# Eight y buffers in the expert stage, handed over four tiles late and behind the gather

## The chip, the cores and the metric

The kernel runs on one core of a Trainium2 chip. The time is that of one launch on the device in microseconds, the median of several runs. The profile is of one further execution, with its own time.

## The reference

x has 8 sequences of 256 tokens with 512 features. First comes gated attention over a context, then a gated mixture of experts: 32 experts, 8 for each token.

```python
x = x + jnp.tanh(g_xattn[0]) * _L0_xattn_ref(_layernorm(x, axis=-1), ctx_512, ctx_512)   # 32 heads of 16, 8 kv heads
x = x + jnp.tanh(g_ffn[0]) * _L0_ffn_ref(_layernorm(x, axis=-1), router_w, w_gate, w_up, w_down)

def _L0_ffn_ref(...):                       # 2048 tokens, H 512, E 32, K 8, I 192
    probs = jax.nn.softmax(x @ router_w.T)
    rw, sel = jax.lax.top_k(probs, K)
    rw = rw / jnp.sum(rw, axis=-1, keepdims=True)
    def body(acc, operand):                 # scan over the 32 experts
        e, wg, wu, wd = operand
        w_e = jnp.sum(jnp.where(sel == e, rw, 0), axis=-1)
        h = jax.nn.silu(x @ wg) * (x @ wu)
        return (acc + h @ wd * w_e[:, None], None)
```

## The kernel before

The kernel has two stages. In the first, up to about 465 us, it goes through the eight sequences: layer norm, attention, the sum `x1`, the second layer norm, the router, and for each token its eight experts. It stores three tables in device memory: `rows_d` (`expert_rows` in the profile: per token its normed features and its 32 expert weights), `acc_d` (`acc`: x1, into which the experts' results are added) and `places_d`, the token numbers sorted by expert.

The second stage is the one that matters here. Each expert's tokens are cut into tiles of 128 rows, at least three tiles an expert, 144 in all for these inputs. The engines work through the tiles in one order, each in its own loop, and hand over by semaphores:

- GpSimd gathers a tile's 128 rows of `rows_d` into one of four x buffers (L569, shown as `probs<-expert_rows`), and adds a finished tile's 128 result rows into `acc_d` (L572, `acc<-x_in`). Both are indirect DMAs that it issues. The four y buffers, out of which the adds go, lie in the memory of `x_in`.
- TensorE transposes x (L831), multiplies by the gate and up weights (L845, L849, L854, in three products of split numbers), transposes h (L837) and multiplies by the down weights (L870, L874). In iteration i it does the gate and up product of tile i+1, the transposes of h of tile i and of x of tile i+2, and the down product of tile i.
- ScalarE copies the transposed x (L1008), applies silu (L1012), copies the tile's token numbers into `add_idx` (L1025) and copies y out of PSUM into its buffer (L1027). It waits for `y_open` ahead of L1025, which says that the buffer may be overwritten.
- VectorE makes the low parts (L1398, L1417), copies the token numbers for a later gather into `gather_idx` (L1400), and forms h (L1406).
- SP loads each expert's weights (L412, L413; 1.15 MB) into one of two slots, as soon as ScalarE and VectorE have split the weights that lay there. The high part of an expert's down weights is taken out of its slot at the first tile of the expert before.

The line `pool.wait_ge(y_sent[(p + 2) % 4], ...)` ahead of the gather of position p of the loop waits until the add of tile i-2 has landed, and `sem_inc(y_open, 1)` then hands that buffer to tile i+2. The gather that follows is that of tile i+6. It needs the x buffer of tile i+2, which is free when that tile has been transposed (`xt_full`) and VectorE has taken its weight column (`wtok_ready`). Then GpSimd reads `opens` out of a list: 16 if tile i is the first of its expert, else 0. With 16 the add of tile i waits until the add of tile i-1 has landed, since rows of two experts can go to the same token, and adds that overlap in time would lose one of the two. Within an expert no token occurs twice, so its adds may overlap. Below, "start" is the first tile of an expert.

Of the kernel before, what the change touches and what calls it, by code (L numbers as in the profile page):

```python
# [14 lines left out]
P = 128  # L15
# [7 lines left out]
def flamingo_block(nc, x, ctx, g_xattn, g_ffn, router_w, w_gate, w_up, w_down, out):  # L23
# [25 lines left out]
    X_AHEAD = 6  # L49
    SLOT_BITS = SLOT.bit_length() - 1  # L50
# [3 lines left out]
    with ExitStack() as stack:  # L54
# [88 lines left out]
        LIST_SLOTS, QUADS = LIST_QUADS + 1, 60  # L143
# [3 lines left out]
        assert MAX_TILES // 4 <= QUADS and 4 * QUADS + 4 <= 2 * P  # L147
# [10 lines left out]
        add_idx = sb("add_idx", [P, 4], I32)  # L158
# [5 lines left out]
        y_ring = x_in_both  # L164
        y = [y_ring[:, i * D:(i + 1) * D] for i in range(4)]
# [54 lines left out]
        x_got = [sem(f"x_got{i}") for i in range(4)]; y_sent = [sem(f"y_sent{i}") for i in range(4)]  # L220
# [215 lines left out]
        def _(pool):  # L436
# [107 lines left out]
            for a in range(4):  # L544
                spare = slice(SPARE + a * P // 2, SPARE + (a + 1) * P // 2)
                pool.dma_start(acc_d[spare, :], zeros[0:P // 2, 0:D]).then_inc(y_sent[a], 16)
# [16 lines left out]
            for a in range(4):  # L563
                pool.wait_ge(y_sent[a], 16)
# [10 lines left out]
            pool.sem_inc(y_open, 2)  # L575
# [8 lines left out]
            quads = pool.value_load(lists[0:1, LIST_QUADS:LIST_QUADS + 1], min_val=1, max_val=MAX_TILES // 4)  # L584
            with pool.Fori(0, quads) as m:

                for p in range(4):
                    pool.wait_ge(y_sent[(p + 2) % 4], m * 16 + (16 if p < 2 else 32))
                    pool.sem_inc(y_open, 1)

                    pool.wait_ge(xt_full, m * 4 + (p + X_AHEAD - 3))
                    pool.wait_ge(wtok_ready, m * 4 + (p + X_AHEAD - 3))
                    hold(pool, pool_hold)
                    ahead = (p + X_AHEAD) % 4
                    gather(ahead, gather_idx[:, ahead:ahead + 1])

                    opens = pool.value_load(lists[0:1, bass.ds(m * 4 + (LIST_FIRST + p), 1)], min_val=0, max_val=16)  # L597
                    pool.wait_ge(y_free, m * 4 + (p + 3))

                    pool.wait_ge(y_sent[(p + 3) % 4], m * 16 + opens + (0 if p == 0 else 16))  # L600
                    hold(pool, pool_hold)
                    add_rows(p, add_idx[:, p:p + 1])
            for a in range(4):
                pool.wait_ge(y_sent[a], quads * 16 + 16)
# [858 lines left out]
```

## Time and profile before

| | |
|---|---|
| median of 3 runs | 1187.95 us (1184.19 to 1194.14) |
| the profiled execution | 1191.46 us |
| its span | 1189.8 us |
| TensorE busy | 987.9 us, 83% |
| VectorE, ScalarE, GpSimd busy | 732.2, 564.1, 591.7 us |
| first and last copy of y (ScalarE L1027) | 491.94 and 1157.06 us |
| stores of the output issued | from 1173.52 us |

The span is what the profile covers; the 1.7 us between it and the execution's time lie around it. Between the first and the last copy of y the 144 tiles go through; the 16 us behind the first store are the output's way out of `acc_d`.

### The profile page before, as it was taken

The numbers are of one execution on the slowest core, as the hardware profiler recorded it, in microseconds if no ns is written. First come the engines' busy times: TensorE is split into PE (matmuls) and PEld (weight loads), VectorE is DVE, ScalarE is ACT, GpSimd is POOL, SyncE is SP. The second block draws the span as 40 slices with busy tenths as digits, with TensorE's granted clock in tenths as the row PEclk, the third lists the DMA queues.
The fourth block names the chain that finished last, engine by engine and source line by source line (L and its number), as shares of the span: only waits on it lengthen the run. The fifth ranks groups of instructions, "written<-read, shape, count | busy, mean of one in ns | idle before, by whom it ended". The sixth has DMA issues, their size and how long they took to land.

```text
span 1189.8 us, 27473 instructions
## 1 busy us (share of the span) xinstructions
PE 987.9 (83%) x6188; PEld 810.3 (68%) x6189; DVE 732.2 (62%) x1832; ACT 564.1 (47%) x1249; POOL 591.7 (50%) x569
## 2 busy tenths in 40 slices
PE   4789887897887731899999998898999999899980
PEld 4567555565664421789878787787878888788870
DVE  7777776777777253476656665565655665566650
ACT  4578666575764510244434453343434443444430
POOL 5121262543534465455655565465555555556661
PEclk9799898898988955899989999999999999999995
DMA  3210201201011031577777878678776878677776
GB/s 105 70 46 16 80 23 58 76 3 57 21 38 40 19 110 55 138 171 172 162 170 171 197 156 195 137 167 183 150 190 146 197 161 188 146 159 159 133 127 194
DMA packets 62844, 142.38 MB, mean 120 GB/s; under 512 B 12080, under 2 KB 14640, under 8 KB 62672
## 3 DMA queue, kind: packets, MB, share of 16 engines
q0 software_dynamic: 37184, 80.67, 34.6%
q1 hardware_dynamic: 25616, 61.19, 16.5%
q8 instruction: 19, 0.31, 0.1%
q14 instruction: 25, 0.20, 0.1%
HBM read 93.49 MB, written 52.00 MB: 122 GB/s over the span
## 4 chain that ended last, share of the span: by engine, by line
DMA 25%; PE 16%; issue 10%; POOL 5%; POOLq 3%; ACT 1%; DVE 0%; DVEq 0%; ACTq 0%
DMA acc<-x_in,add_idx 20%; DMA probs<-expert_rows,gather_idx 5%; PE s_exp L870 3%; PE s_max L845 3%; PE s_max L849 3%; POOL acc L572 2%; PE s_max L854 2%; PE t_ps L831 2%; POOLq L597 2%; PE s_exp L874 2%; POOL places L518 2%; POOL probs L569 1%; PE o_ps L837 1%; PE tq_ps L822 0%; DMA probs<-expert_rows,tile_tokens 0%
## 5 line engine op out<-in xcount | busy, mean ns | idle before, releaser
L572 POOL DMA_INDIRECT acc<-x_in,add_idx x144 | 233.4, 1621 | 103.6 <-DMA acc<-x_in,add_idx 49.0
L569 POOL DMA_INDIRECT probs<-expert_rows,gather_idx x146 | 158.6, 1086 | 194.6 <-issue 159.1
L1398 DVE TENSOR_TENSOR xT_lo<-t_ps,xT_hi 128x512 fp32r<-128x512 f32 x146 | 100.8, 691 | 154.0 <-ACT xT_hi L1008 151.6
L1125 DVE TENSOR_REDUCE maxima<-s_max 128x2 f32<-128x512 f32 x240 | 156.0, 685 | 44.5 <-PE s_max L660 33.8
L932 ACT ACTIVATE probs<-s_exp 128x512 f32<-128x512 f32 x256 | 144.2, 608 | 64.0 <-PE s_exp L677 62.7
L870 PE MATMUL s_exp<-kT,hT_hi 96*128 x576 | 173.8, 424 | 0.0
L518 POOL DMA_INDIRECT places<-token_of_row,place x128 | 125.4, 980 | 49.0 <-issue 38.2
L1012 ACT ACTIVATE silu_g<-s_max (+1 forms) x145 | 48.1, 331 | 200.9 <-PE s_max L854 200.9
L854 PE MATMUL s_max<-qT,xT_lo 128*128 (+1 forms) x580 | 138.7, 361 | 0.0
L845 PE MATMUL s_max<-qT,xT_hi 128*128 (+1 forms) x580 | 131.7, 350 | 1.7 <-ACT xT_hi L1008 1.0
L677 PE MATMUL s_exp<-qT,kT 128*128 128x512 f32 x256 | 112.7, 490 | 23.5 <-DMA qT<-maxT 16.2
L831 PE MATMUL t_ps<-ident,probs 128*128 128x128 f32 x584 | 91.6, 280 | 45.0 <-DMA probs<-expert_rows,gather_idx 38.5
L849 PE MATMUL s_max<-qT,xT_hi 128*128 (+1 forms) x580 | 128.6, 344 | 0.1
L845 PEld LDWEIGHTS s_max<-qT,xT_hi 128*128 128x128 f32 x580 | 108.8, 196 | 18.9 <-issue 6.4
L660 PE MATMUL s_max<-kT,qT 128*128 128x256 f32 x448 | 97.2, 321 | 25.3 <-DVE maxima L1125 23.7
L831 PEld LDWEIGHTS t_ps<-ident,probs 128*128 128x128 f32 x584 | 70.9, 142 | 60.6 <-DMA probs<-expert_rows,gather_idx 49.5
L870 PEld LDWEIGHTS s_exp<-kT,hT_hi 96*128 96x128 f32 x576 | 100.0, 193 | 15.3 <-issue 0.7
L481 POOL TENSOR_TENSOR q_stage<-xn,q_stage 128x256 fp32r<-128x256 f32 x32 | 23.4, 732 | 174.4 <-ACT k_stage L916 174.3
L1008 ACT CAST xT_hi<-t_ps 128x512 fp32r<-128x512 f32 x146 | 85.0, 582 | 48.2 <-PE t_ps L831 41.8
L1406 DVE SCALAR_TENSOR_TENSOR h<-silu_g,w_tok,s_max (+1 forms) x145 | 82.8, 571 | 39.9 <-DVE gather_idx L1400 39.6
L849 PEld LDWEIGHTS s_max<-qT,xT_hi 128*128 128x128 f32 x580 | 106.4, 193 | 1.0 <-issue 0.6
L1415 DVE CAST hT_hi<-o_ps 96x256 fp32r<-96x256 f32 x144 | 59.9, 416 | 71.1 <-PE o_ps L837 71.1
(178 smaller groups left out, 1603.0 us busy)
## 6 DMA issues: line engine op xcount, KB each, us to landing
w_gu<-in_L_ffn_w_gate SPq DMA_DIRECT2D x32, 384.0 KB, 4.7
w_gu<-in_L_ffn_w_up SPq DMA_DIRECT2D x32, 384.0 KB, 6.1
w_dn<-in_L_ffn_w_down SPq DMA_DIRECT2D x32, 384.0 KB, 7.9
expert_rows<-rows_sb SPq DMA_DIRECT2D x8, 544.0 KB, 2.8
x_in<-in_x SPq DMA_DIRECT2D x8, 512.0 KB, 4.9
x_res<-in_x SPq DMA_DIRECT2D x8, 512.0 KB, 4.5
acc<-x SPq DMA_DIRECT2D x8, 512.0 KB, 3.2
out<-acc SPq DMA_DIRECT2D x8, 512.0 KB, 8.1
```

The source lines that it names most:

```text
L518: pool.indirect_dma_start(places_d, bass.IndirectOffsetOnAxis(place[q][:, at:at + 1].bitcast(U32), 0), token_of_row[q][:, c:c + 1], None). ...
L569: pool.indirect_dma_start(xg[slot], None, rows_d, bass.IndirectOffsetOnAxis(tokens.bitcast(U32), 0)).then_inc(x_got[slot], 16)
L572: pool.indirect_dma_start(acc_d, bass.IndirectOffsetOnAxis(tokens.bitcast(U32), 0), y[slot], None, compute_op=ALU.add).then_inc(y_sent[slo ...
L677: pe.matmul(s_exp[half], kT[q][:, j, half, c * P:(c + 1) * P], qT[q][:, 2 * j:2 * j + 2, :], start=True, stop=True).then_inc(sexp_full, 1)
L831: m = pe.transpose(xT_ps[:, c * P:(c + 1) * P], xg[slot][:, c * P:(c + 1) * P], ident[:, :])
L845: pe.matmul(gu_ps[p][:, 0:2 * I], xT_hi[:, c * P:(c + 1) * P], slot_of(gu_hi, c * 2 * I, off, 2 * I), start=(c == 0), stop=False)
L849: pe.matmul(gu_ps[p][:, 0:2 * I], xT_hi[:, c * P:(c + 1) * P], slot_of(gu_lo, c * 2 * I, off, 2 * I), start=False, stop=False)
L854: m = pe.matmul(gu_ps[p][:, 0:2 * I], xT_lo[:, c * P:(c + 1) * P], slot_of(gu_hi, c * 2 * I, off, 2 * I), start=False, stop=(c == DC - 1))
L870: pe.matmul(y_ps[p], hT_hi[:, c * P:(c + 1) * P], slot_of(w, c * D, off, D), start=(c == 0 and w is dn_hi), stop=False)
L932: act.activation(probs[j % 2][:, c, half * 2 * S:(half + 1) * 2 * S], s_exp[half], ACT.Exp, scale=SCORE_SCALE).then_inc(sexp_free, 1)
L1125: dve.tensor_reduce(maxima[:, c, 4 * j + 2 * i:4 * j + 2 * i + 2], banks[u % len(banks)][:, :].rearrange("p (a s) -> p a s", a=2), AX.X, A ...
L1398: dve.tensor_tensor(xT_lo[:, :], xT_ps[:, :], xT_hi[:, :].bitcast(F32), ALU.subtract).then_inc(xt_ready, 1)
```

## The change

The y buffers become eight instead of four. They move from the memory of `x_in` to that of `q_stage`, the stacks of queries, which is free in the second stage. GpSimd's loop covers eight tiles instead of four, and the last eight tiles are written out behind the loop, with gathers in the first four of them only. In each position the gather now comes first, and the hand-over of a y buffer behind it. The hand-over waits for the add of tile i-4 instead of i-2, and goes to tile i+4 instead of i+2. ScalarE's buffer number becomes `i & 7`. The number of tiles is rounded up to a multiple of eight instead of four. The zero fills of the spare rows of `acc_d` are eight smaller DMAs, one for each `y_sent`.

```diff
+    Y_RING, Y_AHEAD = 8, 4
...
-        add_idx = sb("add_idx", [P, 4], I32)
+        add_idx = sb("add_idx", [P, Y_RING], I32)
...
-        y_ring = x_in_both
-        y = [y_ring[:, i * D:(i + 1) * D] for i in range(4)]
+        y_ring = q_stage[:, :, :].rearrange("p c w -> p (c w)").bitcast(F32)
+        y = [y_ring[:, i * D:(i + 1) * D] for i in range(Y_RING)]
...
-            for a in range(4):
-                spare = slice(SPARE + a * P // 2, SPARE + (a + 1) * P // 2)
-                pool.dma_start(acc_d[spare, :], zeros[0:P // 2, 0:D]).then_inc(y_sent[a], 16)
+            spares = 2 * P // Y_RING
+            for a in range(Y_RING):
+                spare = slice(SPARE + a * spares, SPARE + (a + 1) * spares)
+                pool.dma_start(acc_d[spare, :], zeros[0:spares, 0:D]).then_inc(y_sent[a], 16)
...
-            pool.sem_inc(y_open, 2)
+            pool.sem_inc(y_open, Y_AHEAD)
...
-            quads = pool.value_load(lists[0:1, LIST_QUADS:LIST_QUADS + 1], min_val=1, max_val=MAX_TILES // 4)
-            with pool.Fori(0, quads) as m:
-
-                for p in range(4):
-                    pool.wait_ge(y_sent[(p + 2) % 4], m * 16 + (16 if p < 2 else 32))
+            last_oct = pool.value_load(lists[0:1, LIST_OCTS:LIST_OCTS + 1], min_val=1, max_val=MAX_TILES // 8 - 1)
+
+
+            def added(p, m):
+                return m * 16 + (32 if p >= 0 else 16)
+
+            def oct(m, gathers):
+                for p in range(8):
+                    if p < gathers:
+                        pool.wait_ge(xt_full, m * 8 + (p + X_AHEAD - 3))
+                        pool.wait_ge(wtok_ready, m * 8 + (p + X_AHEAD - 3))
+                        hold(pool, pool_hold)
+                        ahead = (p + X_AHEAD) % 4
+                        gather(ahead, gather_idx[:, ahead:ahead + 1])
+
+                    pool.wait_ge(y_sent[(p + Y_AHEAD) % 8], added(p + Y_AHEAD - 8, m))
                     pool.sem_inc(y_open, 1)
 
-                    pool.wait_ge(xt_full, m * 4 + (p + X_AHEAD - 3))
-                    pool.wait_ge(wtok_ready, m * 4 + (p + X_AHEAD - 3))
-                    hold(pool, pool_hold)
-                    ahead = (p + X_AHEAD) % 4
-                    gather(ahead, gather_idx[:, ahead:ahead + 1])
-
-                    opens = pool.value_load(lists[0:1, bass.ds(m * 4 + (LIST_FIRST + p), 1)], min_val=0, max_val=16)
-                    pool.wait_ge(y_free, m * 4 + (p + 3))
-
-                    pool.wait_ge(y_sent[(p + 3) % 4], m * 16 + opens + (0 if p == 0 else 16))
+                    opens = pool.value_load(lists[0:1, bass.ds(m * 8 + (LIST_FIRST + p), 1)], min_val=0, max_val=16)
+                    pool.wait_ge(y_free, m * 8 + (p + 3))
+
+                    pool.wait_ge(y_sent[(p - 1) % 8], m * 16 + opens + (0 if p == 0 else 16))
                     hold(pool, pool_hold)
                     add_rows(p, add_idx[:, p:p + 1])
-            for a in range(4):
-                pool.wait_ge(y_sent[a], quads * 16 + 16)
-                pool.wait_ge(x_got[a], quads * 16 + (32 if a < X_AHEAD - 4 else 16))
+
+            with pool.Fori(0, last_oct) as m:
+                oct(m, 8)
+            oct(last_oct, 4)
+            for a in range(Y_RING):
+                pool.wait_ge(y_sent[a], added(a, last_oct))
             pool.sem_inc(moe_done, 1)
...
-                p, other, slot = act.snap(i & 1), act.snap((i + 1) & 1), act.snap(i & 3)
+                p, other, slot = act.snap(i & 1), act.snap((i + 1) & 1), act.snap(i & 7)
...
-            step(dve.tensor_scalar(whole[0:1, 0:1], tile_end[0:1, E - 1:E], 3.0, None, ALU.add))
+            step(dve.tensor_scalar(whole[0:1, 0:1], tile_end[0:1, E - 1:E], 7.0, None, ALU.add))
+            step(dve.tensor_scalar(whole[0:1, 1:2], tile_end[0:1, E - 1:E], 1.0, None, ALU.subtract))
```

GpSimd's instructions for position 1 of its loop (and the head of position 2) before the change. "ISA" and REGISTER_ALU stand for waits, semaphore increments and register work, TENSOR_LOAD for the reading of `opens`:

```order
L591 REGISTER_ALU [waits y_sent3]
L569 DMA probs<-expert_rows,gather_idx 128x544 [waits xt_full,wtok_ready]
L597 ISA
L597 TENSOR_LOAD lists
L597 ISA x2
L600 ISA [waits y_free]
L572 DMA acc<-x_in,add_idx 2304x512 [waits y_sent0]
```

The same position on GpSimd with the change:

```order
L572 DMA probs<-expert_rows,gather_idx 128x544 [waits xt_full,wtok_ready]
L605 ISA [waits y_sent5]
L605 TENSOR_LOAD lists
L605 ISA x2
L608 ISA [waits y_free]
L575 DMA acc<-q_stage,add_idx 2304x512 [waits y_sent0]
L596 REGISTER_ALU
```

The wait for `y_sent3`, the add of tile i-2, stood ahead of the gather; in its place `y_sent5`, the add of tile i-4, stands behind it. The wait of the add for `y_sent0`, the add of tile i-1, stands as before (it holds up starts only).

The last two positions on GpSimd with the change, which have no gather:

```order
L605 ISA [waits y_sent2]
L605 TENSOR_LOAD lists
L605 ISA x2
L606 REGISTER_ALU
L608 ISA [waits y_free]
L575 DMA acc<-q_stage,add_idx 2304x512 [waits y_sent5]
L605 ISA [waits y_sent3]
L605 TENSOR_LOAD lists
L605 ISA x2
L606 REGISTER_ALU
L608 ISA [waits y_free]
L575 DMA acc<-q_stage,add_idx 2304x512 [waits y_sent6]
```

Before the change every position had one; the gathers of the last four positions read rows that no tile uses.

## Rows read from the trace of the kernel before

**Rows 1.** The page: an engine-shares line (busy us, share), and the chain by line.

```profile
PE 987.9 (83%) x6188; PEld 810.3 (68%) x6189; DVE 732.2 (62%) x1832; ACT 564.1 (47%) x1249; POOL 591.7 (50%) x569
...
DMA acc<-x_in,add_idx 20%; DMA probs<-expert_rows,gather_idx 5%; PE s_exp L870 3%; PE s_max L845 3%; PE s_max L849 3%; POOL acc L572 2%; PE s_max L854 2%; PE t_ps L831 2%; POOLq L597 2%; PE s_exp L874 2%; POOL places L518 2%; POOL probs L569 1%; PE o_ps L837 1%; PE tq_ps L822 0%; DMA probs<-expert_rows,tile_tokens 0%
```

**Rows 2.** Stretches (window, length, busy us per engine, granted clock, DMA share, GB/s).

```profile
492.00:577.00 85.00, 84.26 (x483) 76.44 (x482) 56.26 (x132) 38.71 (x90) 48.80 (x37) 1.00 0.77 168
577.00:1157.00 580.00, 541.09 (x2950) 476.65 (x2948) 351.89 (x817) 252.23 (x544) 333.57 (x246) 0.97 0.76 165
```

**Rows 3.** ScalarE in order of time: copies of y 0, 1, 5, 20, 143.

```profile
491.94 0.59 ACT L1027 COPY x_in<-s_exp  x1
496.16 0.59 ACT L1027 COPY x_in<-s_exp  x1 [0.92 <-PE s_exp L874]
...
512.85 0.59 ACT L1027 COPY x_in<-s_exp  x1
...
576.74 0.59 ACT L1027 COPY x_in<-s_exp  x1
...
1157.06 0.59 ACT L1027 COPY x_in<-s_exp  x1 [0.27 <-PE s_exp L874]
```

**Rows 4.** The page's costliest groups: adds, gathers, x transposes.

```profile
L572 POOL DMA_INDIRECT acc<-x_in,add_idx x144 | 233.4, 1621 | 103.6 <-DMA acc<-x_in,add_idx 49.0
L569 POOL DMA_INDIRECT probs<-expert_rows,gather_idx x146 | 158.6, 1086 | 194.6 <-issue 159.1
...
L831 PE MATMUL t_ps<-ident,probs 128*128 128x128 f32 x584 | 91.6, 280 | 45.0 <-DMA probs<-expert_rows,gather_idx 38.5
```

**Rows 5.** GpSimd, then SP, in order of time, adds 64 to 66.

```profile
800.71 1.58 POOL L572 DMA_INDIRECT acc<-x_in,add_idx  x1 [0.51 <-DMA acc<-x_in,add_idx]
...
803.89 1.58 POOL L572 DMA_INDIRECT acc<-x_in,add_idx  x1 [0.30 <-issue]
811.05 0.98 POOL L569 DMA_INDIRECT probs<-expert_rows,gather_idx  x1 [5.58 <-issue]
812.80 1.58 POOL L572 DMA_INDIRECT acc<-x_in,add_idx  x1 [0.78 <-issue]
...
799.57 0.33 SPq L412 DMA_DIRECT2D w_gu<-in_L_ffn_w_gate  x1
```

**Rows 6.** GpSimd (adds 0, 1, 4, 5, 8, 9), then SP, early in the stage.

```profile
494.97 1.62 POOL L572 DMA_INDIRECT acc<-x_in,add_idx  x1 [0.31 <-issue]
...
498.24 1.58 POOL L572 DMA_INDIRECT acc<-x_in,add_idx  x1 [0.34 <-issue]
...
512.59 1.58 POOL L572 DMA_INDIRECT acc<-x_in,add_idx  x1 [0.79 <-DMA acc<-x_in,add_idx]
...
518.03 1.58 POOL L572 DMA_INDIRECT acc<-x_in,add_idx  x1 [2.43 <-ACT x_in L1027]
...
530.30 1.58 POOL L572 DMA_INDIRECT acc<-x_in,add_idx  x1 [0.30 <-issue]
...
538.26 1.58 POOL L572 DMA_INDIRECT acc<-x_in,add_idx  x1 [4.29 <-DMA acc<-x_in,add_idx]
...
514.97 0.33 SPq L412 DMA_DIRECT2D w_gu<-in_L_ffn_w_gate  x1
...
531.88 0.34 SPq L412 DMA_DIRECT2D w_gu<-in_L_ffn_w_gate  x1
```

**Rows 7.** The last add (GpSimd) and the output's stores (SP).

```profile
1168.66 1.58 POOL L572 DMA_INDIRECT acc<-x_in,add_idx  x1 [2.63 <-DMA acc<-x_in,add_idx]
...
1173.52 5.81 SPq L432 DMA_DIRECT2D out<-acc  x8
```

**Rows 8.** All instructions that write acc, 490 to 1175 us: issue to landing.

```profile
DMA to landing us min/median/max: 4.2/5.2/10.2
```

**Rows 9.** GpSimd in order of time, 35 to 61 us.

```profile
35.41 2.16 POOL L546 DMA_DIRECT2D acc<-zeros  x4
...
60.85 0.73 POOL L481 TENSOR_TENSOR q_stage<-xn,q_stage 128x256 fp32r<-128x256 f32 x1 [22.77 <-ACT k_stage L916]
```

## What the change should do to the time

> **What bounds the kernel now.** I read the page's busy shares and chain first. TensorE is busy 83% of the span, yet the chain that ended last spends 20% of the span in the landing of adds into `acc` and 5% in that of gathers [rows 1]. So from the expert stage on TensorE is not alone in setting the pace. The change touches only that stage, so I next cut it in two [rows 2]: from 492 to 577 us TensorE is busy 84.26 of 85 us at full granted clock; from 577 to 1157 us it is busy 541 of 580 us at 0.97. Then I took the copies of y out of PSUM (ScalarE, one per tile) as a tile clock [rows 3]. Copy 0 starts at 491.94 and copy 5 at 512.85: 4.18 us a tile. Copy 20 starts at 576.74: 4.24 us a tile. Copy 143, the last, starts at 1157.06: (1157.06 - 576.74) / 123 = 4.72 us a tile. TensorE can hold 4.2 us for 85 us, and then something takes half a microsecond a tile, 64 us in all. TensorE's idle time ahead of the x transposes, waiting for gathers, is 38.5 us of that [rows 4]; much of the rest is the lower clock, 0.03 of 580 us = 17 us, and the clock is lower where the idle gaps are.
>
> Who makes the gathers late? GpSimd issues both kinds of indirect DMA. A gather costs it 1.09 us and an add 1.62 us on average [rows 4], with 0.3 us between them, so 3.3 us a tile, below the 4.2 us of TensorE. It falls behind because of waits. In [rows 5], tiles 64 to 66, with 66 the first of an expert: add 64 is issued at 800.71 and add 65 at 803.89 (3.18 us, the floor); then GpSimd idles 5.58 us ahead of the next gather (811.05). That is the hand-over wait: ring slot of tile 68 needs add 64 landed. Behind it stands the gather of tile 72. Add 66 goes out at 812.80, 8.91 us after add 65, because adds of two experts may hit the same token, so the first add of an expert waits until the add before it has landed. Two tiles on it happens again in small: slot 70 needs add 66, which has just gone out. Counting all 144 adds, whose first and last stand in [rows 6, 7] (494.97 and 1168.66, 673.7 us apart): the 31 starts of an expert (split copies mark them) have a mean interval of 8.12 us, the interval two tiles behind a start 4.57 us, and the one right behind a start 3.21 us.
>
> Why 8 us at a start, when an add lands in as little as 4.2 and in the median 5.2 us [rows 8]? SP loads the next expert's 1.15 MB of weights 2 us after the copy of y of an expert's first tile. GpSimd is then some ten microseconds behind: copy 143 at 1157.06, add 143 at 1168.66 [rows 3, 7]. So the adds that the next start waits for are issued into the weight load (799.57 against 803.89, [rows 5]). Early in the stage, where GpSimd is not yet behind, it differs [rows 6]. Add 4 goes out at 512.59, 2.4 us ahead of the load at 514.97, and add 5 could follow at 518.03: less 0.83 us from a wait's end to the issue, add 4 took at most 4.6 us. Add 8 goes out at 530.30, 1.6 us ahead of the load at 531.88, and add 9 follows only at 538.26: 7.1 us. So there is a threshold: an add issued over about 2 us ahead of the load lands in 4.6 us, one issued later takes 7 to 9 us.
>
> **The change, part by part.**
>
> *The hand-over.* At position i GpSimd waited for add i-2 and then gathered; now it gathers first, and the hand-over waits for add i-4, with eight slots. The instructions per tile are the same and in number equal, so the floor stays 3.3 us. What queues behind the hand-over wait now is the load of the `opens` number and add i alone. Add i-4 was issued four tiles, some 16.7 us, earlier; the longest landing in the trace is 10.2 us [rows 8]. So this wait should cost nothing.
>
> *The wait that stays.* Add s of an expert's first tile still waits for add s-1 to land. Nothing in the change shortens it by itself. What it costs depends on how far GpSimd is behind TensorE, so I walk through an expert of four tiles, with the copy of y of its first tile at 0. Unhindered, an add follows its copy by 2.1 us (copy 1 at 496.16, add 1 at 498.24, [rows 3, 6]). The copy of the previous tile is at -3.8 us (an expert's last copy is late by the weight split and the next early), so add s-1 goes out at -1.8. The load comes at +2.12 (514.97 - 512.85), 3.9 us later: beyond the threshold, so the add lands at +2.8 and add s goes out at +3.6, 1.5 us behind its ideal. Add s+1 follows at +6.8 (ideal 6.3); GpSimd's issues can stretch under the load (the means of 1.62 and 1.09 us in [rows 4] are above the usual 1.58 and 0.98 in [rows 5]), so I allow +7.7. Add s+2 is then at 10.5 to 11.0, add s+3, the last, close to its ideal. GpSimd gains 4.2 - 3.3 = 0.9 us on TensorE each tile, so the 1.5 to 2 us are made up within the expert, and the next start finds GpSimd on time again. Adds s and s+1 themselves land late, but no one waits for them: the next start is 13 us away, the hand-over four tiles. What upset this order before was the wait for add i-2, which turned the late landing of add s into a wait two tiles later, and with it the next start into the load. Late is then the matmul stream itself: a gather issued 0.8 us behind copy i must be there for the transposes 2.4 us ahead of copy i+4, 13.5 us later, against a landing of 4 to 10 us.
>
> So the stage goes at TensorE's pace. I take 4.21 us a tile, between 4.18 and 4.24 [rows 3]: 143 x 4.21 = 602 us, and copy 143 starts at 491.9 + 602 = 1094 instead of 1157.1. Gain 63 us (59 to 67).
>
> *The end.* The last add now follows copy 143 by the copy's 0.6 us and a wake-up of 0.83 us instead of 11.6 us (1168.66 - 1157.06). Gain 10 us, at least 8.5 if it behaves as add 0, 3.03 us behind its copy (494.97 against 491.94). The drain (4.9 us from the last add to the stores of the output) and what follows stay [rows 7]. The four gathers that read no needed tile, in the last round, are gone; they sat ahead of the last adds and are inside this term.
>
> *Edits at no cost.* Eight smaller zero fills of `acc` in place of four: four took 2.16 us, so at most 2.2 us more, ahead of an idle stretch of 22.8 us on GpSimd [rows 9]; without that cover it would be 2.2 us. VectorE's one more 1x1 operation ahead of the lists: below 0.2 us, and the lists wait for TensorE there anyway. 144 is a multiple of 8, so no padded tile is added. ScalarE's slot mask and the other memory for y change no instruction's shape.
>
> Sum, against the profiled execution's 1191.46 us: 1191.5 - 63 - 10 = 1118. That execution is 3.5 us above the median of the runs, 1187.95, so I put the median at 1115, and at **1117** with something for disturbed starts.
>
> **A rule weighed.** An add takes 4.6 us clear of a weight load and 7 to 9 us in it [rows 5, 6]. The Trainium skill (DMA: Bandwidth & Descriptors, Queues, rings and completion order) says that each DMA engine takes turns, packet by packet, between the queue rows that have work. By that rule, which the trace bears out, an add and a load that overlap slow each other whichever was issued first, so an add that slips by a microsecond or two pays the whole price: the stage would come out as in rival (a), and as forecast only while GpSimd stays on time.
>
> **The rivals.**
>
> (a) *The start wait keeps GpSimd behind.* If one start slips into the load, its add goes out some 7 us late, and the next last add is 1.7 us or less ahead of its load, so it slips too: with 0.9 us regained a tile, four tiles do not undo 8.1 - 3.3 = 4.8 us. Then the stage is set by GpSimd: 31 starts x 8.12 + 112 x 3.3 = 621 us between first and last add instead of 673.7, 52 less; if only the intervals two tiles behind a start shrink (30 x 1.27 = 38 us, and 2 for the end), 40 less. That gives 1136 to 1148, say 1142. For it: before, after the first few starts, GpSimd never recovered. Against it: before, it had a second wait per expert, and the first start (4.6 us) shows the way out. 17%.
>
> (b) *It slips part of the way through*, for instance after an expert of three tiles, or after a stray slow landing: between the two, some 1128. 9%.
>
> (c) *No change to speak of.* The start wait lengthens to 9.0 us, where 31 x (9.0 + 0.83) + 370 = 674 us is today's time: the added outstanding gather and the closer packing stretch every add in the load. 4%.
>
> (d) *Slower.* The same mechanism past that point: if every start's add landed only after 10.2 us, the longest in the trace [rows 8], the stage would take 31 x 11.03 + 370 = 712 us, 38 more: 1226. It decides at 9.0 us. Against it stands the DMA share, 0.76 in the slow part and 0.77 in the fast part [rows 2]: the same work in 11% less time gives 0.85, not 1. 5%.
>
> **How the numbers follow.** Forecast 65%, time 1117, own range 1107 to 1124 (63 plus or minus 4, the end 8.5 to 10, the runs' spread of 5). The range must take in (a) and (b): 1106 to 1148. A change of 1%, 12 us, is about what a measurement tells from none here. Faster 0.65 + 0.17 + 0.09 = 0.91, same 0.04, slower 0.05.
>
> **What would show it.** Copies of y at 4.2 us a tile to the end, copy 143 near 1094; adds 2 to 4 us behind their copies, not 10; the interval at an expert's start 5 to 6 us instead of 8.1; no idle time of TensorE ahead of the x transposes, and a granted clock of 1.00 through the stage; the last add under 3 us behind the last copy. GpSimd's idle time moves to waits for VectorE's `gather_idx`, since it is then early. The forecast is wrong if adds at expert starts still fall into the weight load, or if TensorE's clock drops without idle gaps, which the 85 us at full pace do not test for 600 us.

## The result, and the profile after the change

The changed kernel takes 1122.8 us (median of 4 runs, 1121.06 to 1125.93) against 1187.6 us before (4 runs): ratio 0.945, 95% interval 0.9405 to 0.9497. The forecast was 1117, range 1106 to 1148. The profiled execution took 1125.93 us; its span is 1124.2 us.

The page first: the engine shares, and the chain that ended last by engine and by line. They answer to [rows 1]. Line numbers are those of the changed kernel: its adds are L575, its gathers L572 and its copies of y L1038. In experiments with added lines they lie a few lines further down.

```profile
PE 970.8 (86%) x6188; PEld 804.3 (72%) x6189; DVE 732.8 (65%) x1834; ACT 551.6 (49%) x1249; POOL 609.7 (54%) x569
...
PE 55%; POOL 2%; issue 1%; DMA 1%; DVE 0%; ACT 0%; POOLq 0%; ACTq 0%
PE s_exp L881 12%; PE s_max L856 9%; PE s_max L865 9%; PE s_max L860 9%; PE s_exp L885 6%; PE t_ps L842 6%; PE o_ps L848 3%; POOL places L520 2%; DMA acc<-q_stage,add_idx 0%; PE tq_ps L833 0%; DMA probs<-expert_rows,tile_tokens 0%; DMA token_of<-places 0%; POOL acc L575 0%; ACT xT_hi L1019 0%; PE tk_ps L828 0%
```

The landing of adds is down from 20% of the span to nothing on the chain, and TensorE's products stand in its place. The stage in two stretches of the same kind as in [rows 2] (window, length, busy us of TensorE, weight loads, VectorE, ScalarE, GpSimd, then granted clock, DMA share, GB/s):

```profile
497.00:582.00 85.00, 85.00 (x486) 76.91 (x484) 57.18 (x134) 38.78 (x89) 57.22 (x40) 1.00 0.81 180
582.00:1101.00 519.00, 518.05 (x2946) 467.02 (x2944) 351.52 (x817) 239.44 (x544) 347.70 (x243) 1.00 0.85 184
```

TensorE is busy for 518 of 519 us, at full clock, where it had 541 of 580 us at 0.97. The copies of y 0, 1 and 143 on ScalarE, as in [rows 3]:

```profile
496.77 0.59 ACT L1038 COPY q_stage<-s_exp  x1
500.99 0.59 ACT L1038 COPY q_stage<-s_exp  x1 [0.91 <-PE s_exp L885]
...
1100.60 0.59 ACT L1038 COPY q_stage<-s_exp  x1 [0.90 <-PE s_exp L885]
```

From copy 0 to copy 143 there are now 603.8 us, 4.22 us a tile, instead of 665.1. That is 61.3 us of the 65.5 by which the profiled executions differ. Adds and gathers in the page's groups, against [rows 4] (the group of x transposes is no longer among the costliest; TensorE has no idle gap over 0.2 us in the stage):

```profile
L575 POOL DMA_INDIRECT acc<-q_stage,add_idx x144 | 238.1, 1654 | 132.2 <-DMA acc<-q_stage,add_idx 58.0
L572 POOL DMA_INDIRECT probs<-expert_rows,gather_idx x142 | 170.2, 1199 | 79.5 <-issue 46.0
```

GpSimd's issues cost more than before (1.65 and 1.20 us on average against 1.62 and 1.09), and it still has time to spare: an add and a gather, with 0.3 us behind each, make 3.45 us of the 4.22 a tile. A start, that of tile 71: GpSimd's add 70, gather and add 71, then SP's weight load, the counterpart of [rows 5, 6]:

```profile
794.62 2.01 POOL L575 DMA_INDIRECT acc<-q_stage,add_idx  x1 [0.30 <-PE t_ps L842]
796.93 1.77 POOL L572 DMA_INDIRECT probs<-expert_rows,gather_idx  x1 [0.30 <-issue]
800.60 1.58 POOL L575 DMA_INDIRECT acc<-q_stage,add_idx  x1 [1.89 <-DMA acc<-q_stage,add_idx]
...
798.08 0.34 SPq L414 DMA_DIRECT2D w_gu<-in_L_ffn_w_gate  x1
```

The add ahead of the start goes out 3.5 us before the load and lands in 5.1 us, so that 5.98 us lie between the two adds. So it is at 27 of the 28 starts with a load near them, the last add 3.2 to 4.2 us ahead of the load; the exception is the start at tile 103, 2.1 us ahead, after the only expert of three tiles, and that one landed in 5.0 us as well. The landings of the adds, 490 to 1105 us, where the trace has them (108 of 144; in the kernel before all):

```profile
DMA to landing us min/median/max: 4.6/5.2/7.6
```

The view of [rows 8], 490 to 1175 us, has some of the output's stores in it, from 1173.52 us on; its 4.2 us is such a store, its 10.2 us an add. The adds alone took 4.6 to 10.2 us, so the prediction's "as little as 4.2" is no add. So the median has stayed and the longest is gone: 28 adds took over 8 us before, and none of those traced does now. What changed besides is which adds are slow. They are now those of the starts themselves (5.8 to 7.6 us), for which nobody waits.

The end, as in [rows 7]: the last two adds and the output's stores.

```profile
1097.89 1.54 POOL L575 DMA_INDIRECT acc<-q_stage,add_idx  x1 [2.61 <-DMA acc<-q_stage,add_idx]
1103.43 1.54 POOL L575 DMA_INDIRECT acc<-q_stage,add_idx  x1 [3.99 <-DMA acc<-q_stage,add_idx]
...
1108.27 5.45 SPq L434 DMA_DIRECT2D out<-acc  x8
```

The last add is 2.8 us behind the last copy, not 11.6.

### The profile page after: what moved, and what is told of

Same layout as the page of the kernel before. It is cut to its first block, busy times and chain, and to the rows that moved or that the text cites. A ratio compares the mean times of both kernels' runs of the same rounds, so it can differ in the third digit from the quotient of the medians.

```text
span 1124.2 us, 27397 instructions
## 1 busy us (share of the span) xinstructions
PE 970.8 (86%) x6188; PEld 804.3 (72%) x6189; DVE 732.8 (65%) x1834; ACT 551.6 (49%) x1249; POOL 609.7 (54%) x569
## 4 chain that ended last, share of the span: by engine, by line
PE 55%; POOL 2%; issue 1%; DMA 1%; DVE 0%; ACT 0%; POOLq 0%; ACTq 0%
PE s_exp L881 12%; PE s_max L856 9%; PE s_max L865 9%; PE s_max L860 9%; PE s_exp L885 6%; PE t_ps L842 6%; PE o_ps L848 3%; POOL places L520 2%; DMA acc<-q_stage,add_idx 0%; PE tq_ps L833 0%; DMA probs<-expert_rows,tile_tokens 0%; DMA token_of<-places 0%; POOL acc L575 0%; ACT xT_hi L1019 0%; PE tk_ps L828 0%
## 5 line engine op out<-in xcount | busy, mean ns | idle before, releaser
L575 POOL DMA_INDIRECT acc<-q_stage,add_idx x144 | 238.1, 1654 | 132.2 <-DMA acc<-q_stage,add_idx 58.0
L572 POOL DMA_INDIRECT probs<-expert_rows,gather_idx x142 | 170.2, 1199 | 79.5 <-issue 46.0
L881 PE MATMUL s_exp<-kT,hT_hi 96*128 x576 | 169.6, 416 | 0.1
L856 PE MATMUL s_max<-qT,xT_hi 128*128 (+1 forms) x580 | 128.3, 343 | 1.2 <-ACT xT_hi L1019 1.0
L860 PE MATMUL s_max<-qT,xT_hi 128*128 (+1 forms) x580 | 126.4, 339 | 0.0
L1038 ACT COPY q_stage<-s_exp x144 | 84.7, 588 | 76.0 <-PE s_exp L885 76.0
L856 PEld LDWEIGHTS s_max<-qT,xT_hi 128*128 128x128 f32 x580 | 104.6, 189 | 18.5 <-issue 7.8
L881 PEld LDWEIGHTS s_exp<-kT,hT_hi 96*128 96x128 f32 x576 | 97.7, 189 | 15.8 <-issue 1.9
L860 PEld LDWEIGHTS s_max<-qT,xT_hi 128*128 128x128 f32 x580 | 104.5, 189 | 0.0
L671 PEld LDWEIGHTS s_max<-kT,qT 128*128 128x128 f32 x448 | 71.6, 207 | 39.9 <-DVE maxima L1136 27.9
L865 PEld LDWEIGHTS s_max<-qT,xT_lo 128*128 128x128 f32 x580 | 95.6, 190 | 0.0
```

The lines of the kernel that those rows point to most:

```text
L572: pool.indirect_dma_start(xg[slot], None, rows_d, bass.IndirectOffsetOnAxis(tokens.bitcast(U32), 0)).then_inc(x_got[slot], 16)
L575: pool.indirect_dma_start(acc_d, bass.IndirectOffsetOnAxis(tokens.bitcast(U32), 0), y[slot], None, compute_op=ALU.add).then_inc(y_sent[slo ...
L671: m = pe.matmul(s_max[u % 2][:, half * S:(half + 1) * S], qT[q][:, 2 * j + i, c * P:(c + 1) * P], kT[q][:, j, half, :], start=True, stop=True)
L856: pe.matmul(gu_ps[p][:, 0:2 * I], xT_hi[:, c * P:(c + 1) * P], slot_of(gu_hi, c * 2 * I, off, 2 * I), start=(c == 0), stop=False)
L860: pe.matmul(gu_ps[p][:, 0:2 * I], xT_hi[:, c * P:(c + 1) * P], slot_of(gu_lo, c * 2 * I, off, 2 * I), start=False, stop=False)
L865: m = pe.matmul(gu_ps[p][:, 0:2 * I], xT_lo[:, c * P:(c + 1) * P], slot_of(gu_hi, c * 2 * I, off, 2 * I), start=False, stop=(c == DC - 1))
```

## The experiments

Below, "lag" is the time from the copy of y of a tile to the issue of its add. The median of the kernel before varied from 1176.3 to 1187.6 us between the five groups of runs, while that of the changed kernel was 1122.8 and 1121.6 us in the two groups that had it. So I compare the experiments' own times with the changed kernel's, taken as 1122, and give the ratio to the kernel before in the same group. These ratios come out higher than in the result's group; those of depth_only, before_no_loads and after_no_loads lie 0.002 to 0.005 above the ranges expected of them.

**Which half of the change: depth or order?** Depth is how many tiles back the add lies for which the hand-over waits, order is whether the gather stands ahead of that wait or behind it. In depth_only the hand-over of the changed kernel stands ahead of the gather again.

```diff
+                    pool.wait_ge(y_sent[(p + Y_AHEAD) % 8], added(p + Y_AHEAD - 8, m))
+                    pool.sem_inc(y_open, 1)
                     if p < gathers:
...
-                    pool.wait_ge(y_sent[(p + Y_AHEAD) % 8], added(p + Y_AHEAD - 8, m))
-                    pool.sem_inc(y_open, 1)
```

> The changed kernel with eight y buffers handed over for tile i-4, but with the hand-over wait ahead of the gather again, as before the change. Theory (what counts is that the wait is for add i-4, issued some 14 us earlier, and no longer for add i-2): the wait costs nothing wherever it stands, so the time is that of the changed kernel, ratio 0.945, between 0.94 and 0.95. Rival (the place behind the gather carries part of the gain, because a late hand-over no longer holds up a gather): ratio 0.96 or above.

Measured: 1121.7 us (1120.64 to 1123.86), ratio 0.952, interval 0.9455 to 0.958. That is the changed kernel's time. The depth alone gives the whole gain, and beside it the order adds nothing.

In order_only the gather of the kernel before stands ahead of the hand-over.

```diff
+                    pool.wait_ge(xt_full, m * 4 + (p + X_AHEAD - 3))
+                    pool.wait_ge(wtok_ready, m * 4 + (p + X_AHEAD - 3))
...
                     pool.wait_ge(y_sent[(p + 2) % 4], m * 16 + (16 if p < 2 else 32))
                     pool.sem_inc(y_open, 1)
```

> The kernel before with the gather moved ahead of the hand-over wait, still four y buffers and the wait for add i-2. Theory (the wait for add i-2 makes GpSimd late two tiles behind each expert's first tile, and then the next start falls into the weight load): the wait still stands ahead of the add, so GpSimd still slips and stays about ten microseconds behind; ratio 0.98 to 1.00, interval at expert starts still about 8 us. Rival (TensorE was slowed by gathers queued behind the wait, and those alone): most of the gain is here, ratio 0.95 to 0.96.

Measured: 1157.9 us (1146.82 to 1161.5), ratio 0.9805, interval 0.972 to 0.989. The expected range began at 0.98, so this is its lower edge, 20 us below the kernel before. The expectation that GpSimd slips as before missed for the first 30 tiles, and the trace tells why. GpSimd's adds 30, 31, 32, 35 and 36, then SP's loads:

```profile
623.26 2.33 POOL L572 DMA_INDIRECT acc<-x_in,add_idx  x1 [2.73 <-DMA acc<-x_in,add_idx]
...
627.18 1.59 POOL L572 DMA_INDIRECT acc<-x_in,add_idx  x1 [0.30 <-issue]
...
634.32 1.58 POOL L572 DMA_INDIRECT acc<-x_in,add_idx  x1 [4.26 <-DMA acc<-x_in,add_idx]
...
644.40 2.27 POOL L572 DMA_INDIRECT acc<-x_in,add_idx  x1 [0.30 <-issue]
...
654.39 1.58 POOL L572 DMA_INDIRECT acc<-x_in,add_idx  x1 [6.44 <-PE t_ps L831]
...
628.72 0.34 SPq L412 DMA_DIRECT2D w_gu<-in_L_ffn_w_gate  x1
...
645.43 0.34 SPq L412 DMA_DIRECT2D w_gu<-in_L_ffn_w_gate  x1
```

The first 30 tiles run at TensorE's pace, lag 2.5 us at each expert's last tile. Then the hand-over wait behind the start at tile 28 (it needs add 28, which landed slowly in the load, 7.0 us) makes add 30 late; add 31, the last of its expert, goes out 1.5 us ahead of the load, and add 32 must wait until 633.5, 6.3 us. Add 35 is then only 1.0 us ahead and costs 9.2 us. From there on the lag is 7 to 15 us until the loads end, and the starts take 8.7 us on average (tiles 58 to 123). So in this trace the order alone puts the slip off, from the second start, at tile 9, to the seventh, at tile 32, and does not prevent it.

**Does one slip last?** This tests rival (a), with the changed kernel and a disturbance of its own making.

```diff
-            with pool.Fori(0, last_oct) as m:
+            with pool.Fori(0, 7) as m:
+                oct(m, 8)
+            for n in range(3):
+                pool.memset(x_in_both[:, :], 0.0).then_inc(stalled, 1)
+                pool.wait_ge(stalled, n + 1)
+            with pool.Fori(7, last_oct) as m:
                 oct(m, 8)
```

> The changed kernel with one artificial stall: three memsets of an unused buffer (about 6.3 us together) on GpSimd ahead of tile 56, the last but one of its expert. Theory of the prediction's rival (a) (once an expert start falls into the weight load, 0.9 us regained a tile doesn't undo the 4.8 us lost a start, so GpSimd stays late): from tile 58 on the intervals at starts are 7.5 to 9 us, adds 8 to 12 us behind their copies of y to the end, and the time is 10 to 18 us above the changed kernel, ratio 0.953 to 0.96. Rival (it recovers in a few experts, so the fast state is the only lasting one): adds 2 to 5 us behind again within some 20 tiles, time 0 to 4 us above the changed kernel, ratio 0.945 to 0.949.

Measured: 1150.4 us (1146.4 to 1156.43), ratio 0.9775, interval 0.971 to 0.984. A stall of 6 us costs 28, more than the 10 to 18 expected; that the kernel stays late is as expected. GpSimd around it: add 55, the stall, adds 56 and 57, a gather, add 58, which is a start, and SP's load:

```profile
725.03 1.58 POOL L575 DMA_INDIRECT acc<-q_stage,add_idx  x1 [0.30 <-issue]
726.05 6.12 POOL L615 MEMSET x_in<- 128x2048 f32 x3
...
734.70 2.41 POOL L575 DMA_INDIRECT acc<-q_stage,add_idx  x1 [0.52 <-ACT q_stage L1043]
...
738.70 1.58 POOL L575 DMA_INDIRECT acc<-q_stage,add_idx  x1 [0.30 <-ACT q_stage L1043]
740.58 0.98 POOL L572 DMA_INDIRECT probs<-expert_rows,gather_idx  x1 [0.30 <-issue]
747.10 1.57 POOL L575 DMA_INDIRECT acc<-q_stage,add_idx  x1 [5.54 <-DMA acc<-q_stage,add_idx]
...
735.87 0.34 SPq L414 DMA_DIRECT2D w_gu<-in_L_ffn_w_gate  x1
```

Add 57 now goes out 2.8 us behind the load and takes 7.6 us; the last adds of the experts that follow meet their loads as well. From tile 58 to 123 the starts take 8.94 us on average (6.03 in the changed kernel), and the lag at an expert's last tile is 8.8 us (2.4). The stretches ahead of the stall, behind it, and behind the last load (at 1036 us; columns as above):

```profile
490.00:730.00 240.00, 240.00 (x1369) 217.06 (x1368) 163.38 (x380) 111.64 (x253) 164.72 (x114) 1.00 0.84 190
730.00:1061.00 331.00, 312.77 (x1724) 277.14 (x1723) 207.85 (x480) 143.87 (x321) 194.09 (x145) 0.98 0.75 172
1061.00:1121.00 60.00, 59.41 (x339) 53.22 (x337) 36.22 (x90) 23.86 (x60) 38.75 (x29) 1.00 0.74 131
```

TensorE idles by more than 1 us and loses clock only in the middle one. Its 18.2 us of idle time there are waits for gathers, ahead of the x transposes (in total, times, longest):

```profile
PE t_ps L847 <- DMA probs<-expert_rows,gather_idx: 18.0, 15, 2.6
```

Where no load is left to meet, the lag shrinks from 9.9 us (tile 129) to 2.4 us (tile 140). So the state lasts as long as there are loads to meet.

**Where is the threshold, and what does each start cost?** Two runs with a stall ahead of tile 16, which has three more tiles of its expert behind it: stall_small with one memset, stall_early with three. The edit is shown against stall_once; its middle part is that of stall_small alone.

```diff
-            with pool.Fori(0, 7) as m:
+            with pool.Fori(0, 2) as m:
...
-            for n in range(3):
+            for n in range(1):
...
-            with pool.Fori(7, last_oct) as m:
+            with pool.Fori(2, last_oct) as m:
```

> The changed kernel with one artificial stall of about 2.1 us (one memset) on GpSimd ahead of tile 16, with three more tiles of its expert to come. Theory (a threshold: an expert's last add must go out some 2 us ahead of the weight load, that is up to 3.8 us behind its copy of y; 0.9 us is regained a tile): add 16 is 4.5 to 5.5 us behind its copy, add 19 below 3.8, and from tile 20 on everything is as in the changed kernel; time as the changed kernel's, 1120 to 1125. Rival (any disturbance tips it): adds 8 us and more behind their copies from tile 30 on, 1140 or above.

Measured: 1120.9 us (1118.3 to 1122.4), as without a stall. The stall, and adds 16, 19 and 20 on GpSimd:

```profile
560.63 2.39 POOL L615 MEMSET x_in<- 128x2048 f32 x1
...
565.54 1.57 POOL L575 DMA_INDIRECT acc<-q_stage,add_idx  x1 [0.52 <-ACT q_stage L1043]
...
575.73 2.01 POOL L575 DMA_INDIRECT acc<-q_stage,add_idx  x1 [0.30 <-PE t_ps L847]
...
582.25 1.57 POOL L575 DMA_INDIRECT acc<-q_stage,add_idx  x1 [2.42 <-ACT q_stage L1043]
```

The lag is 5.1 us at tile 16, then 4.1, 3.1 and 2.5 at tile 19: a microsecond regained a tile, and the start at tile 20 takes 6.5 us.

> The changed kernel with the stall of about 6.3 us ahead of tile 16 instead of tile 56. Theory: add 19 is still 5 us or more behind its copy, so the start at tile 20 falls into the weight load, and GpSimd stays late until the last weight load; the stall at tile 56 cost 28 us over 15 starts of an expert, 1.9 us each, so this one costs 1.9 x 24 = 45 us: 1160 to 1175. Rival (the cost is of the stall, not of every start behind it): 28 us as for tile 56, 1145 to 1153.

Measured: 1167.4 us (1165.35 to 1173.94), ratio 0.986. The stall is 6.12 us long here too. Add 19 goes out at 577.28, 4.5 us behind its copy and only 1.4 us ahead of the load at 578.69, lands in 9.9 us, and add 20 follows at 588.07. The cost is 45 us over the 25 starts from tile 20 to 123; stall_once paid 28 us over 16 starts, 1.75 us each, by which 25 starts make 44 (the expectation counted 24 and 15). So the cost belongs to the starts, not to the stall. It also is the time of the changed kernel in the late state nearly throughout, rival (a) as it really is.

**Is it the load?** First the loads of experts 2 to 31 are left out, of the kernel before and of the changed one.

```diff
                     sp.wait_ge(gu_split, n * 2 + (slot - 1))
                     sp.wait_ge(dn_split, n * 2 + (slot - 1))
-                    load_expert(n * 2 + slot, slot)
+                    sp.sem_inc(w_ready, 1)
```

> The kernel before without the weight loads of experts 2 to 31 (they compute with the weights of experts 0 and 1, so this part of the result is left out); every wait and every semaphore is kept, and the order on GpSimd is that of before. Theory (adds and gathers issued into a weight load land late, and this alone makes the start wait long enough for GpSimd to fall behind): adds land in about 5 us everywhere, the interval at starts is 5.5 to 6.5 us instead of 8.1, TensorE keeps 4.2 us a tile, and the time is near that of the changed kernel, ratio 0.94 to 0.955. Rival (the waits for adds i-2 and i-1 are too long by themselves, load or no load): ratio 0.97 or above.

Measured: 1126.2 us (1125.93 to 1128.34), ratio 0.957, interval 0.951 to 0.963. The kernel before, with its four buffers and its order, is within 5 us of the changed one once the loads are gone, and 5.9 us above after_no_loads, the changed kernel without loads, below. Of the difference between those two profiles, 2.0 us lie in the stage, 2.2 in the lag of the last add and 2.7 in the time of the first copy of y. The starts take 6.0 us instead of 8.1. Its two stretches:

```profile
494.00:579.00 85.00, 85.00 (x489) 77.20 (x487) 57.18 (x135) 38.38 (x89) 59.82 (x41) 1.00 0.68 126
579.00:1098.00 519.00, 517.62 (x2932) 464.82 (x2931) 348.74 (x811) 238.29 (x542) 346.53 (x245) 1.00 0.69 127
```

> The changed kernel without the weight loads of experts 2 to 31 (they compute with the weights of experts 0 and 1). Theory: TensorE sets the pace already, so nothing is gained beyond the noise, ratio to before 0.94 to 0.948, and the start intervals fall little, from 6.1 to 5.5 us. Rival (the weight loads still cost the changed kernel something): 5 us or more below the changed kernel, ratio 0.94 or below.

Measured: 1120.3 us (1119.64 to 1123.25), ratio 0.9525, 1 to 2.5 us below the changed kernel: TensorE sets the pace there, loads or no loads. The starts hardly changed, 5.9 us.

In load_held GpSimd counts the adds it has issued, and SP, for each expert from 3 on, waits behind the splits for that count. stall_load_held has the stall ahead of tile 56 as well.

```diff
                     add_rows(p, add_idx[:, p:p + 1])
+                    pool.sem_inc(adds_out, 1)
...
+                    at = LIST_START + e - 3
+                    sp.wait_ge(adds_out, sp.value_load(lists[0:1, at:at + 1], min_val=0, max_val=MAX_TILES) + 1)
                 load_expert(e, e % 2)
```

> The changed kernel with the 6.3 us stall ahead of tile 56, and SP holds each weight load back until GpSimd has issued the add of the first tile of the expert then running. Theory (a late start costs 8 us only because the add before it meets the weight load): the add before a start never meets a load issued behind it, the starts take 5.5 to 6.5 us even when GpSimd is late, and GpSimd is on time again within about four experts; time 1121 to 1131, against 1150 with the stall and loads not held. Rival (being late costs by itself): 1145 or above.

Measured: 1123.1 us (1121.89 to 1127.46), against 1150.4 with the same stall and loads not held. Add 57, a gather and add 58 on GpSimd, with the same stall ahead, and SP's load:

```profile
745.11 1.58 POOL L578 DMA_INDIRECT acc<-q_stage,add_idx  x1 [0.30 <-ACT q_stage L1047]
747.00 0.98 POOL L575 DMA_INDIRECT probs<-expert_rows,gather_idx  x1 [0.31 <-issue]
751.14 1.57 POOL L578 DMA_INDIRECT acc<-q_stage,add_idx  x1 [3.16 <-PE t_ps L851]
...
750.96 0.33 SPq L414 DMA_DIRECT2D w_gu<-in_L_ffn_w_gate  x1
```

GpSimd is just as late here (add 57 lags 8.8 us), but the load starts only with add 58, and that start takes 6.0 us instead of 8.4. The lag at the experts' last tiles falls 8.8, 7.6, 6.1, 4.3, 2.9, 2.4 us: back on time after five experts, not quite as fast as the four expected.

> The kernel before, four y buffers and hand-over ahead of the gather, with the weight loads held back until the add of an expert's first tile is issued. Theory (with two tiles of depth it does not matter which add meets the load: now add s lands late, and the hand-over two tiles on waits for it): the start interval falls to about 6 us but the interval two tiles on rises from 4.5 to 7 us or more; ratio 0.985 to 1.01. Rival (the start wait alone made the kernel before slow): ratio 0.945 to 0.96.

Measured: 1183.4 us (1179.41 to 1187.95), ratio 1.002, interval 0.999 to 1.006. GpSimd at the start at tile 36 (add 36, gather, add 37, gather, add 38), and SP's load:

```profile
663.31 1.58 POOL L575 DMA_INDIRECT acc<-x_in,add_idx  x1 [2.71 <-DMA acc<-x_in,add_idx]
665.20 0.98 POOL L572 DMA_INDIRECT probs<-expert_rows,gather_idx  x1 [0.30 <-issue]
666.48 1.58 POOL L575 DMA_INDIRECT acc<-x_in,add_idx  x1 [0.30 <-issue]
672.09 0.98 POOL L572 DMA_INDIRECT probs<-expert_rows,gather_idx  x1 [4.02 <-issue]
673.43 1.58 POOL L575 DMA_INDIRECT acc<-x_in,add_idx  x1 [0.36 <-issue]
...
663.13 0.33 SPq L412 DMA_DIRECT2D w_gu<-in_L_ffn_w_gate  x1
```

The starts are quick (5.9 us on average), and two tiles on the hand-over waits for the add of the start, which now lies in the load: 6.6 us on average instead of 4.6. With a depth of two the slow landing is waited for by one of the two, the start or the hand-over; in the changed kernel the hand-over no longer does.

**Controls, and a safer version.** First, on the kernel before, the other memory alone.

```diff
-        y_ring = x_in_both
+        y_ring = q_stage[:, :, :].rearrange("p c w -> p (c w)").bitcast(F32)
```

> The kernel before with nothing changed but the memory of its four y buffers, which lie in the query stacks' memory instead of x_in's. Theory: no effect, ratio 0.995 to 1.005. Rival (the other memory takes the copies or the adds' reads away from a contended place): ratio below 0.99.

Measured: 1184.3 us (8 runs, 1182.7 to 1196.8) against 1178.5, ratio 1.006, interval 1.002 to 1.010: a little outside what was expected, in the other direction than the rival's. Its profile shows the stage of before (starts of 8.1 us, 4.64 us a tile). Why it should be 0.6% slower I can't say; the move is no source of the gain.

> The changed kernel with the weight loads held back until the add of an expert's first tile is issued, without a stall. Theory (the changed kernel is on time anyway and TensorE sets the pace, so this buys only safety against a slip): within 0.3% of the changed kernel run beside it, 1118 to 1125; start intervals 5.5 to 6.2 us. Rival (the start wait still costs something, or the later load comes too late for the next splits): 5 us or more below, or above, the changed kernel.

Measured: 1121.8 us (1118.8 to 1125.49), ratio 0.952, interval 0.947 to 0.957.

> The changed kernel once more, for the comparison on the same chip, and to see whether its first stage was by chance 4.8 us longer in its first profile. Theory (chance, by the granted clock): the first copy of y starts at 489 to 494 us, as in the experiments' profiles. Rival (the eight zero fills or the second memory for y cost the first stage something): 495 us or later again. Time 1120 to 1125.

Measured: 1121.6 us (1119.03 to 1123.61), ratio 0.951, interval 0.946 to 0.955; first copy of y at 493.4 us. after_again is the changed kernel itself in the same group. So holding the loads is free and no faster; the starts still take 6.0 us, which costs TensorE nothing, as GpSimd has the time. It did keep the kernel from staying late behind the one stall that was tried with it, 1123.1 us against 1150.4. No version beat the changed kernel by more than the runs differ.

## Why the prediction was right, and where its sizes were off

**The bound.** Right: TensorE could hold 4.2 us a tile, and does so now for all 144 tiles.

**The hand-over four tiles late costs nothing.** Right. In the slow part of the kernel before (577 to 1157 us) ScalarE waited for the hand-over 76 times, 116.1 us in all:

```profile
ACT add_idx L1025 <- POOLq L589: 116.1, 76, 4.0
```

The waits of the changed kernel show no such line; depth_only adds that the hand-over costs nothing on either side of the gather. The prediction spoke of both parts of the edit without saying which one mattered.

**The walk through an expert.** Its path held, at every start. Two sizes in it were off. The add ahead of a start took 5.2 us, not 4.6, although it was clear of the load, and it went out 2.4 us behind its copy, not 2.0. So add s goes out 4.7 us behind its copy, not 3.6, outside the 2 to 4 that the prediction named as a sign. Without any load the add took 5.0 us, so the row taken for it, add 4 of [rows 6], was a quick one. In the end the lag at an expert's last tile was 2.0 to 2.7 us at 26 of the 28 starts with a load (1.8 and 3.9 us at the other two), and the last add had 1.2 us or more to spare to the threshold of 2 us, but 0.1 us at tile 103. The start interval was 6.1 us, just above the 5 to 6 given.

One reason in it was wrong: that GpSimd's issues stretch under the load. Their means are 1.65 us an add and 1.20 us a gather in before_no_loads and 1.65 and 1.19 in after_no_loads, the same as with all loads in the changed kernel, and lower, 1.62 and 1.09, in the slow kernel before, which has the loads. They go with the pace, not with the loads; why isn't known. Right behind a start, where the prediction allowed 0.9 us for it, the two adds lay 3.17 us apart on average, which is the floor.

**The threshold.** Right, and now shown from both sides. Issued 3.2 us and more ahead of the load, the last add of an expert lands in 4.6 to 5.5 us wherever a profile with loads not held has its landing; so it does 2.1 to 3.0 us ahead (six adds, 4.5 to 5.1 us, for three of them taken as the start interval less 0.83). The next closest cases, 1.5 and 1.6 us ahead, took 6.3 to 7.1 us (three adds), and at 1.0 to 1.4 us ahead it was 9.1 and 9.9 us.

**The sum.** The profiled execution was forecast at 1118 us (1118.2 unrounded) and took 1125.9. The stage took 603.8 us instead of 602 (1.8 us), the last add came 2.8 us behind its copy instead of 1.4 (1.4 us), and the first copy of y came at 496.8 us instead of 491.9 (4.8 us): together 8.0; behind the last add it took 0.3 us less than before. The last of the three is the largest and was taken as unchanged. Most of it looks like scatter between executions: in the profiles of this study, which share the first stage but for the zero fills and the lists, the first copy lies between 489.4 and 496.8 us, at 493.4 in the second profile of the same kernel. Its mean is 492.9 us in the nine profiles with the changed first stage and 491.4 in the five with that of before, so a cost of some 1.5 us isn't ruled out. What makes it vary isn't settled; of the eight zero fills the trace shows 1.8 us more on GpSimd, in its idle stretch, and the first sum into `x1` behind it at 62.4 instead of 61.8 us. VectorE has two more small operations for the lists, not the one of the prediction (1834 against 1832 on the page). The median is 5.8 us above the forecast.

**Rival (a).** The mechanism was right and its price was mis-sized: it was put 25 us above the forecast (1142 against 1117), and stall_early measured 45 us above the changed kernel (1167). The sum for it kept today's 8.1 us a start and set every other interval to the floor of 3.3 us. The others did nearly that (3.34 us between tiles 58 and 123 of stall_once), but the starts there went from 8.4 us in the kernel before up to 8.9. With the small wait two tiles on gone, GpSimd reaches the next start earlier against the load and waits there instead: an add issued 1 us behind a load landed in 8.6 to 10.4 us in the traces, one issued 4 to 4.5 us behind in 7.6 us (median of 52). Of the gain, then, some 45 us come from staying ahead of the loads; what is left, 14 us against the kernel before of the same group and 20 against that of the result, would be the deeper ring's own. This split is rough, as stall_early has its first 19 tiles on time and the stall in it.

**Rival (b).** It did not come in any of the changed kernel's eight launches (1119 to 1126 us). That a slip part of the way through exists is shown by order_only, another kernel; it says nothing of the 9%.

**The rule weighed.** With the loads not held, an expert's last add is slow if issued up to 1.6 us ahead of a load or up to 5.3 us behind (6.2 to 10.4 us); without loads no add took over 5.6 us. The load is slowed as well: in the kernel before the transfer of the down weights lands in 8.0 us in the median of the slow stretch, and in 4.8 to 5.2 us for the three experts loaded before the expert stage. This agrees with the rule that the prediction took from the Trainium skill (DMA: Bandwidth & Descriptors, Queues, rings and completion order), that each DMA engine takes turns, packet by packet, between the queue rows that have work. The traces show that both are slowed, whichever was issued first, and not that turns by packet are the way in which it comes about.

## What to carry to other kernels

Where one wait in a loop is long only when it meets another engine's transfer, ask which phase the two engines have to each other, and whether being late makes the meeting more likely: then there can be two lasting states, and a small edit or a stray stall picks one. Deepen the ring for the waits whose length can't be helped, so that nobody waits for a transfer that overlaps the burst. If a stray delay is to be feared, hold the burst back until the transfer that someone must wait for is issued; by itself, with the short ring, that gained nothing here (before_load_held). To tell such a cause from a plain cost, put one stall of known length into the fast version and see what it costs.

## What the runs showed that I had not expected

A 6.1 us stall on GpSimd cost 28 us at tile 56 and, of the same length, 45 us at tile 16, and 2.4 us at tile 16 cost nothing. The late state scatters more: the runs of the kernel before spread over 1170 to 1194 us, those of the changed kernel over 1119 to 1126. And GpSimd's indirect DMAs took longer to issue at the higher pace, 1.20 us a gather instead of 1.09. A fuller DMA isn't the reason: the share was 0.85 instead of 0.76 in the changed kernel, but 0.69 in before_no_loads, where a gather cost 1.20 us too.

In every profile, with loads and without, the start at tile 53 takes over 7 us. Where the trace has the landing of add 52, that explains all but 1.2 to 1.3 us of it (in after_no_loads 5.4 us, and 7.4 between the adds). What the rest is isn't known.
